# Attention and a mixture of experts in one kernel: layout of gathered high parts, and the order of work where attention ends

### What does this kernel compute?

```python
# x, ctx: (4, 1024, 1024); U (8, 1024, 64), V (8, 64, 1024), W1 (1024, 1024), W2 (1024, 8)
def attention(q, k, v, gamma):      # 32 heads of 128 rows, each a transposed head
    qk = einsum('bhdq,bhdl->bhql', qh, kh) / sqrt(128)
    return gamma * einsum('bhql,bhdl->bhdq', softmax(qk), vh)

def ffn(x):
    h = relu(einsum('bsd,de->bse', x, W1) + b1)
    alpha = softmax(einsum('bse,ek->bsk', h, W2) + b2)
    uvx = einsum('kdr,bskr->bskd', U, einsum('krd,bsd->bskr', V, x))
    return einsum('bsk,bskd->bsd', alpha, uvx)

x = x + attention(layernorm(x), ctx, ctx, gamma)
x = x + ffn(layernorm(x))
```

### Which lines change?

The high parts `nt_hi` of the token tiles are laid out as (K block, token) with 512 contiguous tokens for each K block, in place of (tile, quarter, K block, 32); the low parts keep the old layout. On SyncE the first tiles' loads come before a store and the gains of the last head, and both last gain rows are spread before the weights are loaded. On VectorE the first tiles' statistics come at blocks 5 and 7 of the last head in place of 3 and 5, and the first weight chunk's low part comes before the last scaling of attention. The first tiles' row factors and normalisations move later by two blocks on GpSimd and ScalarE. GpSimd's low queries come before the low probabilities of block 6. ScalarE's wait for the last residual moves into the first hidden block.

```diff
--- before.py
+++ after.py
@@ -180,6 +180,9 @@
+    def first_high_place(u):
+        return shared["nt_hi"][:, u % 2 * 4:u % 2 * 4 + 4, u // 2 * P:(u // 2 + 1) * P]
     def first_out(u):
...
@@ -263,13 +266,13 @@
                 gather(h - 1, n - JB, 1, 1 - parity)
+            if last:
+                load_first(n)
             if not (known and h < 3):
...
                 spread_gain(h - 1, 0)
-            if last:
-                load_first(n)
             gather(h, n, 0, parity)
...
@@ -290,6 +293,8 @@
         gather(h - 1, n - JB, 1, 1)
+        send_gain(h - 1, 1)
+        spread_gain(h - 1, 0)
         store_x1(h - 3, 1)
...
@@ -297,14 +302,13 @@
         load_residual(h - 1, 0)
-        send_gain(h - 1, 1)
-        spread_gain(h - 1, 0)
+        sp.wait_ge(s_scaled, h * 2 - 2)
+        spread_gain(h - 1, 1)
         sp.wait_ge(s_gather[1], heads * GATHERS)
...
         load_residual(h - 1, 1)
-        spread_gain(h - 1, 1)
         store_x1(h - 1, 0)
...
@@ -361,6 +365,8 @@
             for j in range(JB):
+                if j == 6 and not last:
+                    low_queries(h + 1, 1 - parity)
                 low_probs(quarter_in(h, n, j, parity, LOW_LAG))
...
@@ -370,12 +376,10 @@
                     add_residual(h - 2, 0)
-                if j == 6 and not last:
-                    low_queries(h + 1, 1 - parity)
                 if j == 7:
                     low_values(h, parity)
-                if last and j in (4, 6):
-                    first_factor(j // 2 - 2)
+                if last and j == 6:
+                    first_factor(0)
...
@@ -387,6 +391,8 @@
         for j in range(JB):
+            if j == 0:
+                first_factor(1)
             low_probs(quarter_in(h, n, j, 0, LOW_LAG))
...
@@ -524,8 +530,8 @@
                     high_queries(h + 1, n + JB, 1 - parity)
-                if last and j in (5, 7):
-                    normalise_first((j - 5) // 2)
+                if last and j == 7:
+                    normalise_first(0)
...
@@ -534,10 +540,12 @@
             act.wait_ge(s_turn, u + 1)
-            nc.scalar.activation(shared["nt_hi"][first_place(u)], first_out(u), ACT.Copy).then_inc(s_hi, 1)
+            nc.scalar.activation(first_high_place(u), first_turned[u % 2], ACT.Copy).then_inc(s_hi, 1)
...
             high_probs(quarter_in(h, n, j, 0, HIGH_LAG))
+            if j == 1:
+                normalise_first(1)
             first_high(j)
...
@@ -617,6 +625,16 @@
+    def scale_attended(h, n, half, dve):
+        dve.wait_ge(s_pv, n + 4 * half + 4)
+        dve.wait_ge(s_gain_in[half], h * 16 + 16)
+        if not (isinstance(h, int) and h == 0):
+            dve.wait_ge(s_added, h * 2 + half - 1)
+        nc.vector.tensor_tensor(scaled[half][:].rearrange("p (j a c) -> p a j c", j=HALF, c=SB),
+                                attended[half][:].rearrange("p (a j c) -> p a j c", j=HALF, c=SB),
+                                gain_row[half][:].rearrange("p (a c j) -> p a j c", j=HALF, c=SB),
+                                ALU.mult).then_inc(s_scaled, 1)
     def vector(dve):
...
@@ -650,16 +668,6 @@
             nc.vector.reciprocal(inv_sum[half][:], row_sum[b][:, half * HALF:(half + 1) * HALF]).then_inc(s_inv, 1)
-        def scale_attended(h, n, half):
-            dve.wait_ge(s_pv, n + 4 * half + 4)
-            dve.wait_ge(s_gain_in[half], h * 16 + 16)
-            if not (isinstance(h, int) and h == 0):
-                dve.wait_ge(s_added, h * 2 + half - 1)
-            nc.vector.tensor_tensor(scaled[half][:].rearrange("p (j a c) -> p a j c", j=HALF, c=SB),
-                                    attended[half][:].rearrange("p (a j c) -> p a j c", j=HALF, c=SB),
-                                    gain_row[half][:].rearrange("p (a c j) -> p a j c", j=HALF, c=SB),
-                                    ALU.mult).then_inc(s_scaled, 1)
...
@@ -677,8 +685,8 @@
             dve.wait_ge(s_hi, u + 1)
-            at = first_place(u)
-            nc.vector.tensor_tensor(shared["nt_lo"][at], first_out(u), as_f32(shared["nt_hi"][at]),
+            nc.vector.tensor_tensor(shared["nt_lo"][first_place(u)], first_out(u),
+                                    as_f32(first_high_place(u)).rearrange("p k (a c) -> p a k c", c=SB),
                                     ALU.subtract).then_inc(s_lo, 1)
...
@@ -692,7 +700,7 @@
                 if j in (2, 6) and not early:
-                    scale_attended(h - 2, n - 2 * JB, j // 4)
+                    scale_attended(h - 2, n - 2 * JB, j // 4, dve)
                 if j == 2 and not first:
...
@@ -701,8 +709,8 @@
                     variance(h + 1, 1 - parity)
-                if last and j in (3, 5):
-                    first_statistics(j // 2 - 1)
+                if last and j in (5, 7):
+                    first_statistics(j // 2 - 2)
...
@@ -712,20 +720,22 @@
         blocks(n - 1, JB - 1, h - 1)
-        scale_attended(h - 2, n - 2 * JB, 0)
+        scale_attended(h - 2, n - 2 * JB, 0, dve)
         inverse_sums(h - 1, 1, 1)
...
             low_first(u)
-        scale_attended(h - 2, n - 2 * JB, 1)
+        scale_attended(h - 2, n - 2 * JB, 1, dve)
         for u in range(4, 2 * FIRST):
             low_first(u)
-        scale_attended(h - 1, n - JB, 0)
-        scale_attended(h - 1, n - JB, 1)
-    return sync, gpsimd, scalar, tensor, vector
+        scale_attended(h - 1, n - JB, 0, dve)
+    def vector_end(dve):
+        scale_attended(heads - 1, (heads - 1) * JB, 1, dve)
+    return sync, gpsimd, scalar, tensor, vector, vector_end
...
@@ -824,6 +834,11 @@
     GATHERS = 4 * 16
+    def high_place(k):
+        return nt_hi[:, :, k * P:(k + 1) * P].rearrange("p k (a c) -> p a k c", c=32)
     STATISTICS_AT = (1, 2, 5, 6)
...
@@ -932,7 +947,8 @@
             pool.wait_ge(s_nhi, g * GT + (k + 1))
-            nc.gpsimd.tensor_tensor(nt_lo[:, k], nt_raw[:, k], as_f32(nt_hi[:, k]), ALU.subtract).then_inc(s_nlo, 1)
+            nc.gpsimd.tensor_tensor(nt_lo[:, k], nt_raw[:, k], as_f32(nt_hi[:, :, k * P:(k + 1) * P]).rearrange("p k (a c) -> p a k c", c=32),
+                                    ALU.subtract).then_inc(s_nlo, 1)
...
@@ -951,6 +967,8 @@
             act.wait_ge(s_hidden, g * KB + (e + 1))
+            if isinstance(g, int) and g == 0 and e == 0:
+                act.wait_ge(shared["s_added"], 2 * tiles)
             if not (isinstance(g, int) and g == 0 and e < 2):
...
@@ -965,7 +983,7 @@
             act.wait_ge(s_n_in[k], g * GATHERS + GATHERS)
-            nc.scalar.activation(nt_hi[:, k], nt_raw[:, k], ACT.Copy).then_inc(s_nhi, 1)
+            nc.scalar.activation(high_place(k), nt_raw[:, k], ACT.Copy).then_inc(s_nhi, 1)
...
@@ -989,7 +1007,6 @@
         split_weights(0)
-        act.wait_ge(shared["s_added"], 2 * tiles)
         over_groups(act, slot)
...
@@ -1010,8 +1027,8 @@
                         pe.wait_ge(s_gated, g * GT + (e - 1))
-                w, n = ((w1_hi, nt_hi), (w1_lo, nt_hi), (w1_hi, nt_lo))[i]
-                ins = mm(work[e % 2], w[:, k, cols[e]], n[:, :, :, k, :], start=(k == 0 and i == 0),
+                w, n = ((w1_hi, nt_hi[:, k, :]), (w1_lo, nt_hi[:, k, :]), (w1_hi, nt_lo[:, :, :, k, :]))[i]
+                ins = mm(work[e % 2], w[:, k, cols[e]], n, start=(k == 0 and i == 0),
                          stop=(k == KB - 1 and i == 2))
...
@@ -1054,8 +1071,8 @@
                         pe.wait_ge(s_relu, g * KB + (KB + r - 3))
-                w, n = ((v_hi, nt_hi), (v_lo, nt_hi), (v_hi, nt_lo))[i]
-                ins = mm(value_ps[r], w[:, d, r * P:(r + 1) * P], n[:, :, :, d, :], start=(d == 0 and i == 0),
+                w, n = ((v_hi, nt_hi[:, d, :]), (v_lo, nt_hi[:, d, :]), (v_hi, nt_lo[:, :, :, d, :]))[i]
+                ins = mm(value_ps[r], w[:, d, r * P:(r + 1) * P], n, start=(d == 0 and i == 0),
                          stop=(d == KB - 1 and i == 2))
...
@@ -1108,6 +1125,17 @@
+    def low_weights(n, dve):
+        raw, hi, lo = chunks[n]
+        dve.wait_ge(s_whi, n + 1)
+        nc.vector.tensor_tensor(lo, raw, as_f32(hi), ALU.subtract).then_inc(s_wlo, 1)
+    def vector_first(dve):
+        dve.wait_ge(s_w2, 1)
+        nc.vector.tensor_tensor(w2_both[:, :, E:2 * E], w2_raw[:], as_f32(w2_both[:, :, 0:E]),
+                                ALU.subtract).then_inc(s_w2, 1)
+        low_weights(0, dve)
     def vector(dve):
...
@@ -1148,11 +1176,6 @@
                                     ALU.subtract).then_inc(s_glo, 1)
-        def split_weights(n):
-            raw, hi, lo = chunks[n]
-            dve.wait_ge(s_whi, n + 1)
-            nc.vector.tensor_tensor(lo, raw, as_f32(hi), ALU.subtract).then_inc(s_wlo, 1)
...
@@ -1191,7 +1214,7 @@
                     for n in chunks_at(e):
-                        split_weights(n)
+                        low_weights(n, dve)
                 if e in STATISTICS_AT and not last:
...
@@ -1216,13 +1239,9 @@
-        dve.wait_ge(s_w2, 1)
-        nc.vector.tensor_tensor(w2_both[:, :, E:2 * E], w2_raw[:], as_f32(w2_both[:, :, 0:E]),
```

(15 more changed lines are left out.)

### What does the profiler show before the change?

How to read it: one execution, slowest core, us unless ns; L and a number is a source line. 1 busy time by engine, 2 the same in 40 slices (tenths; PEclk the granted TensorE clock), 3 DMA queues, 4 the chain that set the end, 5 groups by cost and what they waited for, 6 DMA issues and landing times.

```text
span 1581.6 us, 20943 instructions
## 1 busy us (share of the span) xinstructions
PE 1526.8 (97%) x6152; PEld 1136.5 (72%) x6152; DVE 984.4 (62%) x1262; ACT 768.1 (49%) x1202; POOL 784.6 (50%) x551
## 2 busy tenths in 40 slices
PE   5999999999999999999779999999999999999999
PEld 3676776676776766777557777778777777777777
DVE  7999999999999999999737333333333233333212
ACT  5777778777877778778544111211211112111210
POOL 3899899899999998999641200202011020100200
PEclk9999999999999999999989999999999999999999
DMA  5999999999999999999881431415223151430503
GB/s 162 285 305 303 301 318 309 299 312 312 300 319 311 294 311 314 299 316 297 257 317 54 126 114 36 151 53 163 76 72 127 53 172 53 119 120 29 158 0 107
DMA packets 146109, 317.41 MB, mean 201 GB/s; under 512 B 29600, under 2 KB 49312, under 8 KB 146080
## 3 DMA queue, kind: packets, MB, share of 16 engines
q1 hardware_dynamic: 119728, 253.34, 51.1%
q10 hardware_dynamic: 26352, 63.71, 11.5%
HBM read 134.26 MB, written 33.82 MB: 106 GB/s over the span
## 4 chain that ended last, share of the span: by engine, by line
PE 50%; SPq 22%; DVE 11%; issue 7%; DMA 5%; POOL 4%; ACT 1%; DVEq 0%; POOLq 0%; ACTq 0%
PE scores L1014 23%; SPq L235 18%; PE attended L1076 11%; PE spare L1058 6%; PE scores L1058 6%; DVE pb L632 5%; DMA pt<-pb 4%; DVE neg_max L623 3%; POOL pt_lo L342 2%; PE scores L568 1%; SPq L241 1%; SPq L247 1%; POOL q_lo L333 1%; SPq L252 1%; DVE stats L637 1%
## 5 line engine op out<-in xcount | busy, mean ns | idle before, releaser
L342 POOL TENSOR_TENSOR pt_lo<-pt,pt_hi 128x512 fp32r<-128x512 f32 (+1 forms) x256 | 401.8, 1576 | 62.9 <-ACT pt_hi L417 62.3
L442 ACT ACTIVATE probs<-scores,neg_max 128x1024 f32<-128x1024 f32 x256 | 285.1, 1114 | 183.7 <-DVE neg_max L623 182.7
L623 DVE TENSOR_REDUCE neg_max<-scores 128x1 f32<-128x1024 f32 x256 | 310.4, 1212 | 33.4 <-PE scores L568 32.5
L632 DVE STREAM_TRANSPOSE pb<-probs 128x1024 f32<-128x1024 f32 x256 | 316.7, 1237 | 17.6 <-DMA pt<-pb 13.1
L568 PE MATMUL scores<-k_hi,q_hi 128*128 128x512 f32 x512 | 227.9, 526 | 30.2 <-ACT probs L442 20.6
L1014 PE MATMUL scores<-nt_hi,w_hi 128*128 128x512 f32 x512 | 206.1, 403 | 7.0 <-DVE w_lo L1155 7.0
L956 ACT ACTIVATE hidden<-scores,b_col 128x512 f32<-128x512 f32 x64 | 44.0, 687 | 333.1 <-PE scores L1014 333.1
L1014 PE MATMUL scores<-nt_lo,w_hi 128*128 128x512 f32 x512 | 205.7, 402 | 0.0
L1014 PE MATMUL scores<-nt_hi,w_lo 128*128 128x512 f32 x512 | 205.1, 401 | 0.0
L935 POOL TENSOR_TENSOR nt_lo<-nt_raw,nt_hi 128x1024 fp32r<-128x1024 f32 x28 | 67.2, 2400 | 264.6 <-ACT nt_hi L968 264.6
L1143 DVE TENSOR_TENSOR ht_lo<-hidden,ht_hi 128x512 fp32r<-128x512 f32 x64 | 44.3, 693 | 244.1 <-ACT ht_hi L959 244.1
(11 more groups left out here) (105 smaller groups left out, 2534.9 us busy)
## 6 DMA issues: line engine op xcount, KB each, us to landing
pt<-pb SPq DMA_DIRECT2D x512, 256.0 KB, 5.3
gain_row<-gains SPq DMA_DIRECT2D x64, 256.0 KB, 5.0
x<-x_out SPq DMA_DIRECT2D x64, 256.0 KB, 5.1
first_n<-x SPq DMA_DIRECT2D x32, 512.0 KB, 3.5
result<-x SPq DMA_DIRECT2D x64, 256.0 KB, 4.2
out<-result SPq DMA_DIRECT2D x64, 256.0 KB, 3.0
x_res<-in_x ACTq DMA_DIRECT2D x61, 256.0 KB, 5.9
k_raw<-in_ctx ACTq DMA_DIRECT2D x30, 512.0 KB, 5.9
```

What stands on the lines that cost most here:

```text
L342: nc.gpsimd.tensor_tensor(pt_lo[2 * parity + half][:, :, keys, :], pt[2 * parity + half][:, :, keys, :], as_f32(hi[half][q][:]), ALU.subtr ...
L442: nc.scalar.activation(probs[j % 2][:], scores[j % 2][:], ACT.Exp, bias=neg_max[:, j:j + 1], accum_out=row_sum[b][:, j:j + 1]).then_inc(s_ ...
L623: nc.vector.tensor_reduce(neg_max[:, j:j + 1], scores[j % 2][:], AX_X, ALU.max, negate=True).then_inc(s_max, 1)
L632: nc.vector.transpose(pb[half][:, :, j % HALF, :], probs[j % 2][:]).then_inc(s_blocks, 1)
```

### How long did it take before?

| what | value |
|---|---|
| time, median of 3 runs | 1584.66 us (1584.57 to 1585.54) |
| profiled execution | 1583.42 us, its span 1581.6 us |
| busy: TensorE / VectorE / GpSimd / ScalarE | 97% / 62% / 50% / 49% |
| mean granted TensorE clock | 0.994 |
| granted clock from 772 to 776 us | 0.50 |
| start of the first transposes of first tiles (L603) | 781.14 us |
| end of the last low part `nt_lo` of a group (L935), start of the next group's products | 1101.02 us, 1102.70 us |

### What was expected?

TensorE, busy 97% of the span, was taken as the bound; 9.0 + 7.7 + 6.3 + 4.8 - 2.5 + 15.4 = 40.7 us, of which 38 came off 1584.7: 1546.5 us, range 1537 to 1560 us.

### What happened to the run time?

New time over old: 0.982, so faster.

The changed kernel takes 1556.06 us (median of 4 runs, 1555.37 to 1557.60) against 1584.68 us before (4 runs): 28.6 us less, ratio 0.982 with a 95% interval of 0.9803 to 0.9837. The profiled execution's span fell from 1581.6 to 1553.6 us, by 28.0 us; the mean granted clock rose from 0.994 to 1.0.

What follows compares the result with a forecast made beforehand.

Steps and rivals of the forecast that it cites:

- the layout: Hidden products: contiguous high parts start every 0.227 us in place of 0.237 us, 1,536 x 0.010 = 15.4 us gained.
- the low queries: Attention heads: computed one GpSimd operation earlier, they end TensorE's 0.3 us wait in each of 29 heads, 9.0 us gained.
- the clock: Behind the two long waits: the lower clock level goes, about 2 us and 2.8 us, together 4.8 us gained.
- the stretch from the last head's block 7 to the first hidden product: End of attention: 6.3 us gained at the first low weights, less 2.5 us charged for the later first normalisation.
- the 7.7 us wait: Last head: the first tiles' statistics hold VectorE; earlier loads and statistics two blocks later remove the wait, 7.7 us gained.
- The new wait for the later normalisation: Seam: transposes wait for the first normalisation, two blocks later; about 3 us of new waiting, charged as 2.5 us.
- The wait for the first low weights: Seam: VectorE does the weights before the last scaling, so of 7.0 us about 0.7 us stays, 6.3 us gained.
- the second slow stretch: Behind the 7.0 us wait: granted clock of 0.54 over 6 us returns to its upper level, worth 2.8 us.
- The danger named: Group boundaries: strided accesses of ScalarE and GpSimd double in time, some 10 us in each of seven, about 1614 us; slower 0.03.

### Why the prediction came out right, and where it was off

The main cause of the measured outcome, 28.6 us less, is two changes of nearly equal worth. The order of work at the seam between attention and mixture gave 12.1 us alone (7.6 to 15.8 us by its interval), and the contiguous high parts alone gave 11.1 us (7.8 to 13.2 us). The earlier low queries alone gave 3.1 us by the medians and 1.7 us by the ratio (from 4.1 us less to 0.6 us more). By the medians that makes 26.3 of the 28.6 us; the other 2.3 us lie within the intervals. Forecast were 1546.5 us with a range to 1560 us, from a sum of 40.7 us of which 38 were taken; 1556.06 us lies in the range, but 9.6 us above its centre. The direction was right, and so was where the seam and the layout gain. The range helped: its slow end asks for only 24.7 us. No term came out clearly too small to make up for the others; four came out too large: the low queries by some 6 us, the layout by some 4, the clock by about 2 and the stretch from the last head's block 7 to the first hidden product by 1.3.

**The low queries, forecast 9.0 us, gave 3.1 us.** This is the step that failed: the sum took TensorE's waits of 0.3 us in 29 heads as time that comes back, and argued only that the low probabilities behind them had slack. The wait did vanish, all 9.0 us of it. But the next limit was barely further: the gathers of transposed probabilities. VectorE may not write the next transposes until they are done, and from 100 to 700 us its waits for them rose from 11.6 to 32.5 us when only the low queries moved. From there the delay runs through maximum and exponential back to TensorE, which in the same stretch waited 11.0 us where it had waited 9.9 us. A head went from (676.41 - 103.44) / 24 = 23.87 us to (673.23 - 101.30) / 24 = 23.83 us in the changed kernel, by the starts of the same product 24 heads apart (before, then after):

```profile
103.44 0.73 PE L568 MATMUL scores<-k_hi,q_lo 128*128 128x512 f32 x2 [0.33 <-POOL q_lo L333]
676.41 0.73 PE L568 MATMUL scores<-k_hi,q_lo 128*128 128x512 f32 x2 [0.33 <-POOL q_lo L333]
```

```profile
101.30 0.62 PE L576 MATMUL scores<-k_hi,q_lo 128*128 128x512 f32 x2
673.23 0.62 PE L576 MATMUL scores<-k_hi,q_lo 128*128 128x512 f32 x2
```

That the DMA work of a head is the limit was tested: with the residual loads in the loop cut to one row (some 0.5 of 7.3 MB of a head) the same move of the low queries was worth 1578.80 - 1566.18 = 12.6 us in place of 3.1 us. The heads then came every (660.35 - 103.05) / 24 = 23.22 us, against 23.69 us with the low queries where they were, and TensorE was busy 99.74 of 100 us. The profile before could have warned of it: in the attention stretch the DMA engines were busy 0.96 of the time at 309 GB/s, and the chain of waits from 600 to 700 us put 39.1% on the queue that issues the gathers (SPq L235), 54.4% after the change (there SPq L238):

```profile
by line: SPq L235 39.1%; issue 14.2%; POOL pt_lo L342 7.6%; DVE pb L632 7.2%; DMA pt<-pb 4.8%; POOL q_lo L333 4.7%; SPq L241 4.5%; DVE neg_max L623 3.6%; SPq L247 3.2%; POOL x_out L350 2.5%; SPq L252 2.5%; DVE stats L637 1.4%; POOL q_scale 
```

```profile
by line: SPq L238 54.4%; issue 10.7%; DMA pt<-pb 10.4%; DVE pb L650 6.6%; SPq L244 5.1%; DVE neg_max L641 4.7%; SPq L250 3.5%; SPq L255 3.3%; DVE stats L655 1.3%; DVE scaled L633 0.5%; DVE inv_sum L670 0.3%; DVE var_scaled L663 0.3%; SPq L2
```

The cut loads were issued by ScalarE and the gathers by SyncE, and still VectorE's waits behind the gathers fell, from 32.5 to 4.6 us with the low queries early. The Trainium skill, "DMA: Bandwidth & Descriptors", section "Issuing engines are not separate DMA queues", says that transfers from any issuing engine run on the same 16 DMA engines and interleave; these runs agree with that. But the cut also shortened ScalarE's own issues (median 356 to 256 ns) and SyncE's (a gather 1019 to 966 ns), so what exactly is scarce, bytes or time of issuing, stays open.

**The layout, forecast 15.4 us, gave 11.1 us.** The forecast took the full 10 ns between old hidden products (0.237 us apart) and expert products (0.227 us), for 1,536 products. In place of that, the high products came to 230.6 ns on average, about 6 ns less, and the low ones, still strided, from 236.9 to 235.6 ns: 1,536 x 6.25 + 768 x 1.3 = 10.6 us. The mis-sized term is thus the 10 ns. Expert products have contiguous operands on both sides; a high product stands beside a strided low one. When the low products read contiguous runs as well, a stretch of 36 products started every 0.2267 us (227.8 ns on average over 90 us) and the kernel took 0.9752 of the time before in place of 0.982.

**The seam: long waits of 7.7 and 7.0 us, and the clock.** The prediction said that the 7.7 us wait comes from VectorE standing in the first tiles' statistics until their loads land. The traces agree; in the kernel before:

```profile
767.62 1.29 DVE L668 BATCH_NORM_STATS2 stats<-first_n 128x6 f32<-128x512 f32 x2 [7.97 <-DMA first_n<-x]
```

and in the changed one, where these statistics stand two blocks later and their loads are issued from 756.90 us in place of 761.34 us, with no wait:

```profile
762.32 1.24 DVE L676 BATCH_NORM_STATS2 stats<-first_n 128x6 f32<-128x512 f32 x2
```

Which of the two moves does it wasn't tried apart. With the wait the slow clock behind it went too: block 5 to block 7 of the last head went from 15.85 to 5.90 us, 9.95 us, where 7.7 + 2 were forecast. From block 7 to the first hidden product 2.50 us were saved, where 6.3 less 2.5 were forecast. The new wait for the later normalisation was 3.4 us against 3 us forecast, and it was met with others: 1.9 us behind the later normalisations (0.5 us before), while the wait for low parts shrank from 2.7 to 0.3 us. The wait for the first low weights kept 1.9 us and not 0.7 us.

Before, the granted clock was 0.50 from 772 to 776 us and 0.54 from 815 to 821 us; in the profiled execution of the changed kernel it is 1.00 in every stretch of the seam, although TensorE idles 3.4 us once. That was partly luck. With the seam alone changed, the same wait of 3.4 us was followed by a granted clock of 0.50 from 773.7 to 780.5 us; with the low parts contiguous too, it was 0.51 from 779.0 to 782.4 us, and again 0.51 for 3.4 us from 806.3 us, behind a wait of 2.6 us for the first low weights. So the new order removes the long waits but doesn't secure the clock. And the 2.8 us that the second slow stretch was to give back show only as 0.7 us in the mixture of the kernel with the seam alone, where two short waits (1.1 us for a low hidden part, 0.4 us for a residual sum) appeared that were not there before. Why those arise wasn't tried.

**The danger named, strided writes and reads at the group boundary,** didn't come: ScalarE's high parts take 1060 ns in the new layout and 1062 ns in the old, GpSimd's low parts 2402 and 2398 ns, and no wait at a group boundary appeared.

### What carries over to other kernels?

A wait on the busiest engine is worth only the distance to the next limit: before its sum is added to a forecast, follow a chain of waits within one steady stretch. Here its largest part, 39.1%, was a DMA queue at a DMA share of 0.96, and only about a third of the waits came back (3.1 of 9.0 us), or less by the ratio. Where products with different moving operands alternate, the gain of making some contiguous is smaller than the difference between pure streams, and the rest comes only with the last strided one. Work for a next stage that is put on an engine in the critical loop of the last one belongs behind the arrival of its data: two blocks later, with the loads issued 4.4 us earlier, saved 9.95 us here and cost a new wait of 3.4 us.

### What did the runs show of the hardware?

- A moving operand of 16 runs of 32 float32-sized elements (128 bytes each) costs a 128x512 product about 10 ns against one contiguous run of 512 (236.9 against 226.7 ns from start to start, at a granted clock of 1.00), and part of it falls on the products beside it (231.6 and 229.6 ns for contiguous ones beside a strided one, 228.6 and 227.5 ns with that one contiguous too). The Trainium skill, "SBUF — State Buffer", section "Door 1: The DMA port swizzle", tells of 16-byte cachelines, with full bandwidth for consecutive accesses within a line and a penalty for each access that crosses to a new line. Runs of 128 bytes fill 8 such lines, so by that alone both layouts change lines equally often, and the traces still show 10 ns between them; here the measurement decides.
- ScalarE writes 128x1024 elements of high parts as 32 runs of 32 in the new layout in 1060 ns, against 1062 ns in the old one, and GpSimd, which reads them, takes 2402 against 2398 ns.
- Waits of TensorE of 7.7 and 7.0 us left a granted clock of 0.50 to 0.54 (1.2 GHz level) in the 4 to 6 us behind them; a wait of 3.4 us in the changed kernel left it at 1.00 (2.4 GHz), but in two kernels with the same seam the same wait was followed by 0.50 for 6.8 us and 0.51 for 3.4 us, the 1.2 GHz level.
- 0.5 MB less of 7.3 MB per head, on another engine's queue, took the DMA share from 0.96 to 0.91 and the pace of a head from 23.79 to 23.22 us with the low queries early.
